# Branch products spread over the first two down products, the last two down products merged, one z product moved, Gram inside X

### What is the reference?

```python
xn = _layernorm(x)
# Mamba2
x_branch, z_branch = jnp.split(xn @ in_proj_w.T, 2, axis=-1)
x_branch = silu(causal_conv4(x_branch, conv_w) + conv_b)     # per channel, 4 taps
proj = x_branch @ x_proj_w.T                                 # X (1024), dt (16), B (128), C (128)
dt = softplus(dt @ dt_proj_w.T + dt_proj_b)
A = -exp(A_log) * dt
Y = ssd(X * dt, A, B, C) + X * D                             # chunked scan, state carried over chunks
attn = (Y * silu(z_branch)) @ out_proj_w.T
# FFN, q(w) rounds w / mean|w| to -1, 0, 1
hidden = sigmoid(xn @ q(w1).T) * (xn @ q(w2).T)
ffn = hidden @ q(w3).T
return x + attn + ffn
```

### Which lines change?

The eight branch products of the next block stand at eight places in the first two down products, three in the first and five in the second, each behind a few of the down product's 22 matmuls. The down products of chunks 2 and 3 run together, step by step over the FFN's 11 tiles. After each of the first eight steps TensorE signals that it has read that tile (`hid_read`), and the parts of the next block's branch are written to those places of the arena as they come free; VectorE finishes the last two down products behind the low parts. One of the two z products ahead of dt moves to the place of the third, ahead of the first scan; the third goes behind the second X product; all z products use one bank. The first X product starts ahead of the Gram product, which runs after X's first three matmuls. ScalarE makes `dst` a little later, VectorE the first gate behind the softplus.

```diff
--- before.py
+++ after.py
@@ -29,7 +29,8 @@
 
 PE_EVENTS = {"x_turned": 4, "branch_mm": 8, "z_mm": 8, "b_mm": 1, "dt_mm": 1, "c_mm": 1, "cs_mm": 1,
              "cst_mm": 1, "b_turned": 1, "g_mm": 1, "x_mm": 8, "off_mm": 8,
-             "diag_mm": 16, "st_mm": 8, "y_turned": 8, "out_mm": 4, "up_mm": 22, "down_mm": 4}
+             "diag_mm": 16, "st_mm": 8, "y_turned": 8, "out_mm": 4, "up_mm": 22, "down_mm": 4,
+             "hid_read": 8}
 ACT_EVENTS = {"xt_hi": 4, "raw": 8, "acc": 8, "tap": 8, "silu_tanh": 8, "s_hi": 8, "z_tanh": 8,
               "bt": 1, "du": 1, "ct": 1, "cst": 1, "ecs_dec": 2, "dst": 1, "btok": 1, "xs": 8, "xdt_hi": 8,
               "relu": 16, "exp": 16, "m_hi": 16, "yt_hi": 8, "up_tanh": 11, "hid_hi": 11}
@@ -49,7 +50,8 @@
 BESIDE_PROJ = [4, 4, 4]
 BESIDE_UNIT = [[3, 3, 3, 3], [3, 3, 3, 3], [2, 2, 1, 1], [1, 2, 2, 1],
                [2, 1, 1, 1], [2, 1, 1, 1], [2, 1, 1, 1], [2, 1, 1, 1]]
-FOLLOWING = [[0], [1], [2], [3, 4], [5], [6, 7], [], []]
+
+FOLLOWING = {(0, 5): 0, (0, 7): 1, (0, 9): 2, (1, 0): 3, (1, 2): 4, (1, 4): 5, (1, 6): 6, (1, 8): 7}
 
 
 def at(block, name, n):
@@ -195,10 +197,6 @@
         def slot(ring, n):
 
             return n % ring, (n // ring + 1) * DMA
-
-        def z_bank(u):
-
-            return banks[0] if u == 1 else banks[1]
 
         def prep_cuts():
 
@@ -384,17 +382,17 @@
 
             def project_z(b, u):
                 c, hf = units[u]
-                if u >= 2:
+                if u:
                     pe.wait_ge(S["gate"], at(b, "gate", u - 1))
                 elif b:
-                    pe.wait_ge(S["out_ready"], at(b - 1, "out_ready", 1 - u))
-                elif u == 0:
+                    pe.wait_ge(S["out_ready"], at(b - 1, "out_ready", 1))
+                else:
                     pe.wait_ge(S["w2_lo"], 1)
                 n = 0
                 for k in range(kd):
                     for act, wt in passes(xt, win):
                         n += 1
-                        i = pe.matmul(z_bank(u)[:], act[:, k, c * P:(c + 1) * P],
+                        i = pe.matmul(banks[1][:], act[:, k, c * P:(c + 1) * P],
                                       wt[:, k, di + hf * half:di + (hf + 1) * half],
                                       start=(n == 1), stop=(n == 3 * kd))
                 i.then_inc(S["z_mm"], 1)
@@ -449,15 +447,16 @@
                                   ct[:, c * P:(c + 1) * P], start=True, stop=True)
                 i.then_inc(S["g_mm"], 1)
 
-            def project_x(b, u):
+            def project_x(b, u, between=lambda: None):
                 c, hf = units[u]
                 if u:
                     pe.wait_ge(S["xs"], at(b, "xs", u - 1))
-                else:
-
-                    pe.wait_ge(S["gate"], at(b, "gate", 1))
+                elif b:
+                    pe.wait_ge(S["out_ready"], at(b - 1, "out_ready", 0))
                 n = 0
                 for k in range(ki):
+                    if k == 1:
+                        between()
                     for act, wt in passes(s_parts, wx):
                         n += 1
                         i = pe.matmul(banks[0][:], act[:, k, c * P:(c + 1) * P],
@@ -546,22 +545,24 @@
                                           part[:, k, :], start=(n == 1), stop=(n == 2 * kd))
                     i.then_inc(S["up_mm"], 1)
 
-            def ffn_down(b, c, between):
-                if c == 0:
-                    pe.wait_ge(S["up_tanh"], at(b, "up_tanh", 10))
-                elif c == 1:
-                    pe.wait_ge(S["hid_f"], at(b, "hid_f", 10))
-                n = 0
+            def ffn_down(b, together, between):
+
                 for m in range(kf):
-                    if m == kf // 2:
-                        between()
-                    if c == 0:
-                        pe.wait_ge(S["hid_lo"], at(b, "hid_lo", m))
-                    for p in range(2):
-                        n += 1
-                        i = pe.matmul(banks[c][:], hid[:, m, p, c * P:(c + 1) * P], q3[:, m, :],
-                                      start=(n == 1), stop=(n == 2 * kf))
-                i.then_inc(S["down_mm"], 1)
+                    for c in together:
+                        between(c, m)
+                        if m == 0 and c == 0:
+                            pe.wait_ge(S["up_tanh"], at(b, "up_tanh", 10))
+                        elif m == 0 and c == 1:
+                            pe.wait_ge(S["hid_f"], at(b, "hid_f", 10))
+                        if c == 0:
+                            pe.wait_ge(S["hid_lo"], at(b, "hid_lo", m))
+                        for p in range(2):
+                            i = pe.matmul(banks[c][:], hid[:, m, p, c * P:(c + 1) * P], q3[:, m, :],
+                                          start=(m == p == 0), stop=(m == kf - 1 and p == 1))
+                        if m == kf - 1:
+                            i.then_inc(S["down_mm"], 1)
+                        elif c == chunks - 1 and m < PER["hid_read"]:
+                            i.then_inc(S["hid_read"], 1)
 
             pe.wait_ge(D["ident_in"], DMA)
             turn(0)
@@ -593,12 +594,11 @@
                                 pe.matmul(banks[7][:, 0:3], ones[:], tsum[:],
                                           start=True, stop=True).then_inc(S["mag_all"], 1)
 
+                aside()
                 project_z(b, 0)
-                project_z(b, 1)
+                project_dt(b)
                 if b == 0:
                     pe.wait_ge(S["stage_lo"], 2 * kd + ki)
-                aside()
-                project_dt(b)
                 aside()
                 if b:
                     pe.wait_ge(S["out_ready"], at(b - 1, "out_ready", 3))
@@ -608,8 +608,7 @@
                 pe.wait_ge(S["acc"], at(b, "acc", 4))
                 project(b, banks[4], di + ns).then_inc(S["c_mm"], 1)
                 turn_b(b)
-                gram(b)
-                project_x(b, 0)
+                project_x(b, 0, lambda: gram(b))
                 for u in range(len(units)):
                     before_chunk(b, u)
                     aside()
@@ -618,7 +617,7 @@
                     aside()
                     if u == 0:
 
-                        project_z(b, 2)
+                        project_z(b, 1)
                     scan(b, u)
                     aside()
                     if u + 1 < len(units):
@@ -628,7 +627,7 @@
                         pe.wait_ge(S["wout_lo"], ki)
                     if u and u % 2 == 0:
                         project_out(b, u // 2 - 1)
-                    if 0 < u < len(units) - 2:
+                    if u + 2 < len(units):
                         project_z(b, u + 2)
                 if b == 0:
                     pe.wait_ge(S["tern_q"], 2 * pieces_per)
@@ -644,16 +643,12 @@
                     turn(b + 1)
                 if b == 0:
                     pe.wait_ge(S["tern_q"], n_ff)
-                for c in range(chunks):
-                    def between():
-                        if b < nb - 1:
-                            for m in FOLLOWING[2 * c]:
-                                x_branch(b + 1, m)
-
-                    ffn_down(b, c, between)
-                    if b < nb - 1:
-                        for m in FOLLOWING[2 * c + 1]:
-                            x_branch(b + 1, m)
+                def between(c, m):
+                    if b < nb - 1 and (c, m) in FOLLOWING:
+                        x_branch(b + 1, FOLLOWING[c, m])
+
+                for together in ((0,), (1,), (2, 3)):
+                    ffn_down(b, together, between)
 
 
 
@@ -706,6 +701,13 @@
                 act.activation(tnh[m % 2][:], branch[m], ACT.Tanh,
                                scale=0.5 / CONV_SCALE).then_inc(S["silu_tanh"], 1)
 
+            def s_hi(b, m):
+                act.wait_ge(S["silu"], at(b, "silu", m))
+                if b:
+
+                    act.wait_ge(S["hid_read"], at(b - 1, "hid_read", m // 2))
+                act.copy(s_parts[0][:, m, :], branch[m]).then_inc(S["s_hi"], 1)
+
             def stage_hi(n, dst, wide):
                 s, landed = slot(4, n)
                 act.wait_ge(D[f"stage{s}"], landed)
@@ -718,7 +720,7 @@
                     act.wait_ge(S["gate"], at(b, "gate", u - 2))
                 else:
                     act.wait_ge(S["silu"], at(b, "silu", 6 + u))
-                act.activation(tnh[u % 2][:], z_bank(u)[:], ACT.Tanh,
+                act.activation(tnh[u % 2][:], banks[1][:], ACT.Tanh,
                                scale=0.5 / (XN_SCALE * W_SCALE)).then_inc(S["z_tanh"], 1)
 
             def project_x(b, u):
@@ -846,13 +848,10 @@
                             prep_second(*before[0])
                             before[0] = (kind, n)
 
-                for m in range(ki):
-                    act.wait_ge(S["silu"], at(b, "silu", m))
-                    if b and m == 0:
-                        act.wait_ge(S["down_mm"], at(b - 1, "down_mm", 3))
```

(54 more changed lines are left out.)

### Where does the old version spend its time?

One profiled execution on the slowest core, in us unless ns is written; L12 is line 12 of the kernel. 1 busy time (PEld: TensorE's weight loads), 2 busy tenths in 40 slices (PEclk: granted clock), 3 DMA queues, 4 the chain that ended last, 5 costly groups with the idle time before them and its releaser, 6 DMA issues.

```text
span 1750.6 us, 24993 instructions
## 1 busy us (share of the span) xinstructions
PE 1651.6 (94%) x9490; PEld 808.4 (46%) x9490; DVE 1035.2 (59%) x1674; ACT 842.8 (48%) x1742; POOL 443.2 (25%) x465
## 2 busy tenths in 40 slices
PE   6578799999999999999999999999999899999999
PEld 3234344444444444444444454444544444444444
DVE  7756875566555655655545665556645565565552
ACT  6675445454354543455344562455435554355531
POOL 3232202133032320233212331213403233023320
PEclk9789999999999999999999999999999999999999
DMA  6353330111001110021100110011100111001100
GB/s 221 110 183 113 110 101 19 44 49 43 19 25 51 47 49 6 20 64 46 38 11 28 55 55 25 13 48 51 43 19 24 44 55 49 1 25 56 48 20 24
DMA packets 47080, 89.68 MB, mean 51 GB/s; under 512 B 5968, under 2 KB 6736, under 8 KB 46960
## 3 DMA queue, kind: packets, MB, share of 16 engines
q1 hardware_dynamic: 46960, 88.08, 16.2%
HBM read 79.41 MB, written 8.65 MB: 50 GB/s over the span
## 4 chain that ended last, share of the span: by engine, by line
PE 83%; DVE 9%; issue 3%; ACT 3%; DMA 1%; POOL 1%; SPq 0%; ACTq 0%; DVEq 0%; POOLq 0%
PE bank L545 17%; PE bank L463 17%; PE bank L527 9%; PE bank L381 7%; PE bank L562 7%; PE bank L397 6%; PE bank L407 5%; PE bank L502 3%; PE bank L479 3%; PE bank L494 2%; DVE arena L1184 2%; PE bank L517 2%; DVE mdc L958 1%; PE bank L420 1%; DVE mdc L952 1%
## 5 line engine op out<-in xcount | busy, mean ns | idle before, releaser
L463 PE MATMUL bank<-wx_hi,arena 128*128 128x512 f16 x1024 | 316.3, 380 | 0.0
L545 PE MATMUL bank<-xt_hi,q 128*128 128x512 f16 x704 | 267.1, 379 | 0.0
L545 PE MATMUL bank<-xt_lo,q 128*128 128x512 f16 x704 | 267.0, 379 | 0.0
L1280 POOL TENSOR_TENSOR xs<-xs,dsk 128x512 f32<-128x512 f32 x64 | 66.7, 1042 | 647.5 <-DVE xdt L1018 647.5
L463 PE MATMUL bank<-wx_lo,arena 128*128 128x512 f16 x512 | 194.6, 380 | 0.0
L1031 DVE TENSOR_TENSOR edc<-edc,gt 128x512 f32<-128x512 f32 x128 | 92.1, 760 | 116.6 <-ACT edc L755 116.6
L463 PEld LDWEIGHTS bank<-wx_hi,arena 128*128 128x128 f16 x1024 | 100.7, 98 | 128.7 <-issue 16.1
L562 PE MATMUL bank<-q,arena 128*128 128x512 fp8e4 x704 | 160.1, 379 | 0.0
L750 ACT ACTIVATE edc<-csl,csv 128x128 f32<-128x128 f32 x512 | 155.8, 390 | 0.0
L1089 DVE SCALAR_TENSOR_TENSOR full<-tnh,bank 128x512 f32<-128x512 f32 x88 | 60.5, 688 | 115.6 <-PE bank L545 114.4
L780 ACT CAST arena<-full 128x512 f16<-128x512 f32 x88 | 54.6, 620 | 136.8 <-DVE full L1089 136.8
(11 more groups left out here) (170 smaller groups left out, 3206.2 us busy)
## 6 DMA issues: line engine op xcount, KB each, us to landing
csl<-sums SPq DMA_DIRECT2D x128, 256.0 KB, 3.3
res<-w_ffn SPq DMA_DIRECT2D x41, 256.0 KB, 3.6
res<-x SPq DMA_DIRECT2D x32, 256.0 KB, 4.1
out<-res SPq DMA_DIRECT2D x32, 256.0 KB, 2.0
arena<-w_x SPq DMA_DIRECT2D x8, 640.0 KB, 4.9
yac<-x SPq DMA_DIRECT2D x16, 256.0 KB, 2.7
gate<-x SPq DMA_DIRECT2D x16, 256.0 KB, 3.5
arena<-w_in SPq DMA_DIRECT2D x8, 512.0 KB, 6.0
```

The lines of the kernel that those rows point to most:

```text
L463: i = pe.matmul(banks[0][:], act[:, k, c * P:(c + 1) * P], wt[:, k, hf * half:(hf + 1) * half], start=(n == 1), stop=(n == 3 * ki))
L545: i = pe.matmul(banks[2 * (m % 2) + j][:], q12[:, j, k, m * P:(m + 1) * P], part[:, k, :], start=(n == 1), stop=(n == 2 * kd))
L1280: pool.tensor_tensor(by_head(xs[u % 2][:], hd), by_head(xs[u % 2][:], hd), heads_over(dsk[:], hf * hph, hph, hd), ALU.mult).then_inc(S["sk ...
```

### How long did it take before?

| | us |
|---|---|
| time, median of 3 runs (1752.93 to 1755.4) | 1754.78 |
| the profiled execution's own time | 1752.37 |
| its span in the profile | 1750.6 |
| TensorE matmul busy | 1651.6 (94%) |
| VectorE busy | 1035.2 (59%) |
| ScalarE busy | 842.8 (48%) |
| GpSimd busy | 443.2 (25%) |
| TensorE waits before L420, the dt products, for the low parts (8 times, longest 19.3) | 35.2 |
| TensorE waits before L494, the scan (11 times, longest 4.4) | 27.7 |

### What did the forecast say?

The prediction took TensorE to bound the kernel, its idle time mostly ahead of the step-size products and the scan. It summed 15.9 + 13 + 1.5 + 4.5 - 3.6 = about 31 us of gain, hence 1723 us, range 1712 to 1738.

### Faster or slower?

Change in run time: -2.5%.

The changed kernel takes 1710.1 us (median, 1709.73 to 1710.45) beside 1754.16 us before, a ratio of 0.975 (95% interval 0.9735 to 0.9764): 44.1 us less, where 31 us were forecast; the forecast range began at 1712 us. The span of the profiled execution falls from 1750.6 to 1708.6 us, 42.0 us (before, that execution took 1752.37 us, 1.8 us under the median).

What follows compares the result with a forecast made beforehand.

Steps and rivals of the forecast that it cites:

- The wait ahead of the step-size products goes: At the step-size products: parts start inside the last two down products, done 2 us early; the wait goes, gain 15.9 us.
- The moved z product covers the wait at the second scan: At the scan's second unit: the z product behind the second X product (2.59 us) covers the 1.83 us wait; 13 us.
- Half of the slow first B product comes back: Behind the step-size wait: clock falls to 0.63, cause untold; half of 7 x 1.3 us counted as gain, 4.5 us.
- Gram inside X: At the first X product: running Gram inside X hides about 0.2 us a block, 1.5 us in all.
- Block 0 and the end cost 3.6 us: Block 0 loses a z product that covered its start (2.6 us); the last two stores come together (1 us).
- The forecast's strongest way to a slower kernel: Parts still queue behind the last down products: wait grows 2.6 us a block, 18 us; without scan gain 1773 us; slower 0.05.

### Why the direction was right and the size too small

The main cause: TensorE bounds the kernel, and in the seven blocks behind the first it no longer waits. Over 1400 us, from the FFN of block 0 into the last block, it was busy for 1369.0 us before and for 1400.0 us after. With the waits goes the slower clock that followed one of them. Measured 44.1 us, forecast 31 us; the list below goes by the spans of the two profiled executions, which differ by 42.0 us.

- *The wait ahead of the step-size products goes, 15.9 us.* Right: it fell from 15.9 to 0.0 us. The low parts ended 1.9 us before they were needed; 2 us had been forecast. Shown by undoing it: with the parts started only behind the last down product, and all else of the change kept, the kernel took 1745.9 us, 35.8 us more, with 22.8 us of waits back at that place and slow products behind them. With one z product less as cover, the early parts are what the change stands on.
- *The moved z product covers the wait at the second scan, 13 us.* Right in mechanism: the wait fell from 15.3 to 2.5 us, 12.8 us. With the z products alone put back the kernel took 1728.0 us, 17.9 us more. Beside the wait itself (1.83 us a block), the scan behind it took 0.86 against 0.70 us, the state product 1.10 against 1.02 us, and 0.09 us of idle time stood between them: 0.33 us a block, 2.3 us in all, which the forecast left out. Another 3.4 us of the 17.9 are two falls of the clock that only the undone kernel shows.
- *Half of the slow first B product comes back, 4.5 us.* This is the step that failed, by size; it is the largest part of the shortfall. The forecast saw the first B product take 6.47 us at a granted clock of 0.63 and its twin 5.19 us, couldn't tell whether the wait or the narrow step-size products brought the clock down, and counted half of 1.3 us a block. The wait does: with it gone the clock stays at 1.00 through the same narrow products, and B takes 5.20 us. In the kernel before with ten wide products put into the wait, so that it was filled and nothing came earlier, B took 5.20 us too. So the whole of it comes back, and it was more than one block showed: in the seven blocks before, the first B product took 7.24, 6.82, 6.59, 6.47, 6.41, 6.37 and 6.35 us, and the step-size products, which the forecast left out, 18.4 us together. Against 5.20 and 2.40 us in each block after, that is 9.85 and 1.56 us more, 11.4 us in all, 6.9 more than counted.
- *Gram inside X, 0.2 us a block.* Too small: X follows C after 1.33 us instead of 1.83, 0.5 us a block and 3.5 us in all, 2.0 more than counted. Only the wait that the profile names had been counted, not the slower Gram behind it (1.16 against 0.89 us). With Gram alone put back the kernel took 1713.1 us.
- *Block 0 and the end cost 3.6 us.* The sum is near, 3.9 us, but its halves are not: 2.6 us had been counted for block 0 and 1 us for the last stores. Block 0 takes 3.7 us longer up to its first down product, where the wait ahead of its step sizes grew from 19.3 to 23.5 us; the end takes 0.2 us longer.

Together: 15.9 + 12.8 + 2.3 + 11.4 + 3.5 - 3.9 = 42.0 us, what the spans show. Even with the clock term in full the forecast would have stood at about 38 us; the rest are the slow start at the scan and Gram.

The forecast's strongest way to a slower kernel was parts that still queue behind the last down products: the wait would grow by 2.6 us a block, with no gain in the scan. In the kernel with the late parts it grew by 1.0 us a block only (15.9 to 22.8 us), and the gain in the scan stayed, so at 1745.9 us it still took less time than the kernel before.

What stays open: the spread of the branch products and the merging of the last two down products weren't undone by themselves, so what they give next to the early parts has no number of its own. The steps undone one at a time add up to more than the whole (35.8 + 17.9 + 3.0 = 56.7 us): undoing one also brings costs that the kernel before didn't have, a longer wait with more slow products behind it or falls of the clock at the scan, so the 35.8 us are not the gain of the early parts alone.

### What carries over to other kernels?

A short wait of the bounding TensorE can cost more than its length: here 2.3 us of waiting a block brought 1.6 us of slower products behind it. So when a wait is to go, add what the products behind it lose against equal ones elsewhere in the same profile, in every block and not in one. Whether the idle time is the cause can be tested by filling it: here that alone brought the products back to full speed. A covering product is worth most where the longest chain between engines ends: one z product moved by a few places took away a 1.83 us wait that it had been too early to cover, but it could leave its old place only because the work that it had covered was started earlier.

### What did the runs show of the hardware?

The granted clock followed what the engine had done just before. Idle for about 2.3 us and then at narrow 16-column products, it fell in all seven later blocks of the kernel before (0.71 to 0.81 over the next nine microseconds, a mean of its levels 1.2 and 2.4 GHz); the same narrow products without the wait left it at 1.00 in all seven. Whether such a wait would do it without the narrow products behind it was not tested. In the trace the first six of the B product's 24 matmuls start 0.42 us apart on average (946.59 to 949.10 us), the later ones 0.22 us, and that is 6.47 us against 5.20 us. Four in a row of the slow ones take 1.71 us, 427.5 ns each, and 24 at full speed 5.18 us, 215.8 ns each. The Trainium skill, "TensorE: Matmul & The Clock Gate", Part 1, gives 215.7 ns from start to start of 512-column products at the upper level and 426.7 ns at the lower. The trace agrees at both.

Not expected: the same 1.83 us wait at the second scan is followed by a fall in some blocks and not in others. In the kernel before it was in none of seven; with the z products put back, or with the other wait filled, in two of seven, at 1.7 us each. The Trainium skill says on the same page, in the same part, that the activity is judged on a beat of its own that doesn't follow the program, so that one kernel shows different numbers of slow products. The two of seven would fit that; the page speaks of the start of a kernel, and no run here tests it.

Such falls can also spread the times: the ten executions of the kernel with the filled wait lie 10.7 us apart, with a mean granted clock of 0.985 in the fastest and 0.979 in the slowest. That a wait always widens the spread is not shown. The four of the changed kernel, which has no such wait, lie 0.7 us apart, but four of the kernel with Gram alone put back, which has none either, lie 2.7 us apart, and thirteen of the kernel before, which has both waits, 3.4 us.
